# Expert outputs of four pairs combined on TensorE, scattered once per pair into one table

## The edit

The slots of the pairs get their tokens ahead of the loop. Four pairs form a gang. For each pair VectorE compares its 128 tokens with the tokens of its own and the later pairs of the gang and writes 0/1 matrices; TensorE multiplies the weighted rows of this and the earlier pairs of the gang by them, in a half-precision high and low part. A token's sum so appears at its last place in the gang. Rows that occur again later in the gang, and empty places, go to spare rows behind the table. Each pair has one scatter of 112 rows into the table `acc`, which takes over what `out` held before; a scatter waits for all four of the gang before it. `acc` is copied to `out` at the end. The loop over pairs also has two instead of three banks for the up products, and its steps are one pair later.

```diff
-        odd = nc.dram_tensor("odd", (T + CAP, D), F32, kind="Internal").ap()
+        acc = nc.dram_tensor("acc", (T + GANG * P, D), F32, kind="Internal").ap()
...
-            sp.dma_start(odd[0:T, :].rearrange("(b p) d -> p b d", p=P), zero[:, :].unsqueeze(1).broadcast_to([P, NB, D])).then_inc(zero_in, 16)
+            sp.dma_start(acc[T:T + GANG * P, :].rearrange("(b p) d -> p b d", p=P), zero[:, :].unsqueeze(1).broadcast_to([P, GANG, D])).then_inc(zero_in, 16)
...
+            for j in range(GANG):
+                sp.wait_ge(add_in[j], 16 * (NPAIR // GANG))
+            for k in range(4):
+                rows = slice(T // 4 * k, T // 4 * k + T // 4)
+                sp.dma_start(out[rows, :].rearrange("(p r) d -> p (r d)", p=P), acc[rows, :].rearrange("(p r) d -> p (r d)", p=P)).then_inc(sum_in, 16)
...
             for k in range(NPAIR):
-                for w, to in ((0, out), (1, odd)):
-                    rows = slice(LANE * w, LANE * w + CAP)
-                    pool.wait_ge(ys_ok, k + 1)
-                    at_least(pool, add_in[w], 16 * k)
-                    pool.indirect_dma_start(to[:, :], bass.IndirectOffsetOnAxis(ap=dst[:, 2 * k + w:2 * k + w + 1], axis=0),
-                                            ys[k % 3][rows, :], None, compute_op=ALU.add).then_inc(add_in[w], 16)
-            for w in range(2):
-                pool.wait_ge(add_in[w], 16 * NPAIR)
-            pool.dma_start(out[0:T, :], odd[0:T, :], accum_op=ALU.add, max_dma_last_dim=8192).then_inc(sum_in, 16)
+                j = k % GANG
+                pool.wait_ge(ys_ok, k + 1)
+                if j == 0 and k:
+                    for i in range(GANG):
+                        pool.wait_ge(add_in[i], 16 * (k // GANG))
+                pool.indirect_dma_start(acc[:, :], bass.IndirectOffsetOnAxis(ap=dst[0:USED, k:k + 1], axis=0),
+                                        ys[j][0:USED, :], None, compute_op=ALU.add).then_inc(add_in[j], 16)
...
+            for g in range(NPAIR // GANG):
+                act.wait_ge(row_mm, g + 1)
+                act.copy(tokrow[:, GANG * g:GANG * g + GANG, :], TB[g % 2][:, :].rearrange("p (k l) -> p k l", k=GANG)).then_inc(row_ok, 1)
             shared_rows(3)
...
+            def evac_z(k):
+                act.wait_ge(z_mm, k + 1)
+                at_least(act, add_in[k % GANG], 16 * (k // GANG))
+                act.copy(ys[k % GANG][:, :], ZB[k % 2][:, 0:D]).then_inc(ys_ok, 1)
...
+            def repeats(half):
...
+                for k in range(NPAIR // 2 * half, NPAIR // 2 * half + NPAIR // 2):
+                    later = tokrow[:, k:k + GANG - k % GANG, :].rearrange("p k l -> p (k l)")[:, LANE:]
...
+                    dve.tensor_scalar(sg[k % 2][:, 0:n // 2].bitcast(F16), later, tpair[:, k:k + 1], None, ALU.is_equal, ALU.add,
+                                      accum_out=again[:, k:k + 1]).then_inc(flag, 1)
...
+            def matches(k):
...
+                dve.tensor_scalar(same[g % 2][:, SAME[j]:SAME[j] + n], tokrow[:, k:k + GANG - j, :].rearrange("p k l -> p (k l)"),
+                                  tpair[:, k:k + 1], None, ALU.is_equal).then_inc(same_ok, 1)
 
             def weighted(k):
...
-                dve.tensor_scalar(ys[k % 3][:, :], YB[k % 2][:, 0:D], wpair[:, k:k + 1], None, ALU.mult).then_inc(ys_ok, 1)
+                dve.tensor_scalar(yw[k % YW][:, 0, :], YB[k % 2][:, 0:D], wpair[:, k:k + 1], None, ALU.mult).then_inc(yhi_ok, 1)
+                dve.wait_ge(yhi_ok, k + 1)
+                dve.scalar_tensor_tensor(out=yw[k % YW][:, 1, :], in0=YB[k % 2][:, 0:D], scalar=wpair[:, k:k + 1], in1=yw[k % YW][:, 0, :],
+                                         op0=ALU.mult, op1=ALU.subtract).then_inc(yw_ok, 1)
...
+                matches(k)
+                if k < 2:
+                    repeats(k)
+                if k == 1:
+                    destinations()
+                if k > 1:
                     weighted(k - 2)
...
+            def combine(k):
...
+                for i in range(j + 1):
+                    a = SAME[i] + (j - i) * P
+                    for half in range(2):
+                        ins = pe.matmul(ZB[k % 2][:, 0:D], same[g % 2][:, a:a + P], yw[(k - j + i) % YW][:, half, :],
+                                        start=(i + half == 0), stop=(i == j and half == 1))
+                ins.then_inc(z_mm, 1)
             for k in range(NPAIR):
...
                 pair_up(k)
                 if k == 0:
-                    tokens_weights()
-                    pair_turn(0)
-                    pair_down(0)
+                    slot_weights()
+                if k > 0:
+                    pair_turn(k - 1)
                 if k > 1:
-                    pair_turn(k - 1)
+                    pair_down(k - 2)
                 if k > 2:
-                    pair_down(k - 2)
+                    combine(k - 3)
```

More of the change, by code:

```diff
@@ L53 @@
 NPAIR, LANE = NE // 2, 64
+GANG = 4
+USED = LANE + CAP
 FIND = 8
@@ L691, in mixture @@
     ROW = D + NE
+    SAME = [sum(GANG - i for i in range(j)) * P for j in range(GANG + 1)]
+    YW = 5
     with ExitStack() as es:
@@ L734, in mixture @@
         gm, gif, *kp = (xbT[:, 1, i * NB * 8:(i + 1) * NB * 8].rearrange("p (b g) -> p b g", b=NB) for i in range(2 + TOPG))
-        pcol = sb("pcol", [CAP, 1])
-        twp = sb("twp", [P, 2, NE])
         wpair = sb("wpair", [P, NPAIR])
-        inv = sb("inv", [CAP, NE])
-        dst = sb("dst", [CAP, NE], U32)
+        tpair = sb("tpair", [P, NPAIR])
+        spare = sb("spare", [P, NPAIR])
+        again = sb("again", [P, NPAIR])
+        moved = sb("moved", [P, NPAIR])
+        limit = sb("limit", [P, 1])
+        lift = sb("lift", [P, 1])
+        dst = sb("dst", [P, NPAIR], U32)
+        ones = sb("ones", [P, P], F16)
+        same1 = sb("same1", [P, SAME[GANG]], F16)
+        same = WSD[:, :, :].rearrange("p c n -> p (c n)").bitcast(F16)[:, 0:SAME[GANG]], same1
+        tokrow = cum[:, 0:NPAIR * P].rearrange("p (k l) -> p k l", k=NPAIR)
+        spread = xbT[:, 0, 0:NPAIR * P // 2].bitcast(F16).rearrange("p (k l) -> p k l", k=NPAIR)
+        yw = [WSG[:, :, :, :].rearrange("p c a f -> p (c a f)")[:, 2 * D * i:2 * D * i + 2 * D].rearrange("p (a n) -> p a n", a=2) for i in range(YW)]
         sg = [sb(f"sg{i}", [P, 512]) for i in range(2)]
@@ L750, in mixture @@
         eaT = [acf[i][0:IH, 2 * INNER:2 * INNER + 2 * P].rearrange("p (m q) -> p m q", m=2) for i in range(2)]
-        ys = [acf[i // 2][:, 640 + D * (i % 2):640 + D * (i % 2) + D] for i in range(3)]
+        ys = [acf[i // 2][:, 640 + D * (i % 2):640 + D * (i % 2) + D] for i in range(GANG)]
         bank = [es.enter_context(nc.psum_tensor(f"mbank{i}", [P, 512], F32)) for i in range(8)]
@@ L756, in mixture @@
         XB = bank[5], bank[0], bank[6], bank[1]
-        EB, YB, ET = bank[0:3], bank[3:5], bank[5:7]
+        EB, YB, ET = bank[0:2], bank[3:5], bank[5:7]
+        ZB = bank[2], bank[7]
         mc_ok, mc2_ok = sem("mc_ok"), sem("mc2_ok")
@@ L767, in mixture @@
         ranks_ok, found_ok, toki_ok, xg_in = sem("ranks_ok"), sem("found_ok"), sem("toki_ok"), [sem(f"xg_in{r}") for r in range(R)]
-        tw_ok, tw_mm, tw48_ok, dst_ok = sem("tw_ok"), sem("tw_mm"), sem("tw48_ok"), sem("dst_ok")
+        tw_ok, tw_mm, dst_ok = sem("tw_ok"), sem("tw_mm"), sem("dst_ok")
         xb_mm, xb_ok = sem("xb_mm"), [sem("xb_ok_even"), sem("xb_ok_odd")]
@@ L774, in mixture @@
         eup_mm, es_ok, ea_ok, eaT_mm, eaT_ok, y_mm, ys_ok = (sem(n) for n in ("eup_mm", "es_ok", "ea_ok", "eaT_mm", "eaT_ok", "y_mm", "ys_ok"))
-        sum_in = sem("sum_in")
-        add_in = [sem("add_in_even"), sem("add_in_odd")]
+        sum_in, yw_ok = sem("sum_in"), sem("yw_ok")
+        add_in = [sem(f"add_in{j}") for j in range(GANG)]
+        tt_ok, tt_mm, tp_ok, spread_ok, row_mm, row_ok = (sem(n) for n in ("tt_ok", "tt_mm", "tp_ok", "spread_ok", "row_mm", "row_ok"))
+        flag, same_ok, yhi_ok, z_mm, lanes_ok = sem("flag"), sem("same_ok"), sem("yhi_ok"), sem("z_mm"), sem("lanes_ok")
         def product(c):
@@ L809, in _ @@
             sp.dma_start(out[T:T + CAP, :], zero[0:CAP, :]).then_inc(zero_in, 16)
-            sp.dma_start(odd[T:T + CAP, :], zero[0:CAP, :]).then_inc(zero_in, 16)
-            sp.dma_start(odd[0:T, :].rearrange("(b p) d -> p b d", p=P), zero[:, :].unsqueeze(1).broadcast_to([P, NB, D])).then_inc(zero_in, 16)
+            sp.dma_start(acc[T:T + GANG * P, :].rearrange("(b p) d -> p b d", p=P), zero[:, :].unsqueeze(1).broadcast_to([P, GANG, D])).then_inc(zero_in, 16)
             sp.wait_ge(wt_ok, 1)
@@ L818, in _ @@
                 sp.wait_ge(ro_ok, 4 * k + 4)
-                sp.dma_start(out[512 * k:512 * k + 512, :].rearrange("(b p) d -> p b d", p=P), X[:, 4 * k:4 * k + 4, :]).then_inc(ro_in, 16)
+                sp.dma_start(acc[512 * k:512 * k + 512, :].rearrange("(b p) d -> p b d", p=P), X[:, 4 * k:4 * k + 4, :]).then_inc(ro_in, 16)
             sp.wait_ge(ro_in, 16 * 4)
@@ L824, in _ @@
                 ring.load(sp, k)
```

(144 more changed lines are left out.)

## What the kernel has to compute

```python
slot = jnp.where(pos < C, flat_e * C + pos, E * C)          # C = 48 places per expert
buf = jnp.zeros((E * C + 1, h)).at[slot].set(x[tok_idx])
xb = buf[:E * C].reshape(E, C, h)
g, u = jnp.split(jnp.einsum('ech,ehf->ecf', xb, w_gate_up), 2, axis=-1)
yb = jnp.einsum('eci,eih->ech', silu(g) * u, w_down)
out = jnp.einsum('tk,tkh->th', topk_w, yflat[slot].reshape(T, K, h))   # yflat: yb's rows
out = out + silu(gs) * us @ ws_down                          # shared expert
return x + out
```

## The kernel as it stood

| what | value |
|---|---|
| median of three runs | 409.04 us (405.89 to 412.06) |
| the profiled execution's own time | 406.55 us |
| its span | 404.8 us |
| TensorE, matmuls, busy | 311.9 us (77%) |
| VectorE / ScalarE / GpSimd busy | 218.0 / 194.0 / 165.5 us |
| mean granted TensorE clock | 0.916 |
| VectorE, weighted eviction of a pair (L1116) | 0.484 us, x16 |
| ScalarE, a pass over 128x512 from PSUM (L384) | 0.600 us |
| TensorE in 370 to 380 us | busy 1.60 of 10 us |
| first scatter issued | 317.5 us |

### Profiler output for the unedited kernel

How to read it: one execution, slowest core, us unless ns; L and a number is a source line. 1 busy time by engine, 2 the same in 40 slices (tenths; PEclk the granted TensorE clock), 3 DMA queues, 4 the chain that set the end, 5 groups by cost and what they waited for, 6 DMA issues and landing times. The chain is left out here.

```text
span 404.8 us, 9209 instructions
## 1 busy us (share of the span) xinstructions
PE 311.9 (77%) x2986; PEld 209.2 (52%) x2986; DVE 218.0 (54%) x598; ACT 194.0 (48%) x370; POOL 165.5 (41%) x249
## 2 busy tenths in 40 slices
PE   0668999999999999999884879789888995864000
PEld 0446777767676777776562334546467442331000
DVE  4495777777776777777655358996114321111000
ACT  3136786777677776776663745432324221110000
POOL 4453444433344444332002002545872245777620
PEclk9986999999999999999997599999999999895555
DMA  6311114444355344432100361111337793222265
GB/s 186 133 33 35 36 52 116 126 123 117 107 135 140 102 129 127 130 73 86 42 2 0 132 225 71 28 52 59 98 101 220 219 274 52 24 28 27 25 111 105
DMA packets 35035, 39.27 MB, mean 97 GB/s; under 512 B 8032, under 2 KB 29120, under 8 KB 34752
## 3 DMA queue, kind: packets, MB, share of 16 engines
q1 hardware_dynamic: 24082, 21.55, 18.4%
q10 hardware_dynamic: 8030, 11.93, 10.4%
q0 software_dynamic: 2896, 5.44, 8.0%
HBM read 26.36 MB, written 10.32 MB: 91 GB/s over the span
## 5 line engine op out<-in xcount | busy, mean ns | idle before, releaser
L384 ACT ACTIVATE pw<-bank 128x512 f32<-128x512 f32 x128 | 76.7, 600 | 45.4 <-PE bank L615 34.2
L491 DVE TENSOR_REDUCE mx<-bank 128x4 f16<-128x512 f32 x128 | 87.2, 684 | 16.2 <-PE bank L591 15.4
L261 POOL TENSOR_TENSOR rot<-t 128x256 f32<-128x256 f32 x30 | 21.2, 726 | 93.3 <-DVE t L484 93.3
L604 PE MATMUL bank<-qst,kz 128*128 128x128 f16 x512 | 50.0, 221 | 4.0 <-DMA qst<-mxs 3.3
L591 PE MATMUL bank<-kz,qst 128*128 128x512 f16 x128 | 49.5, 388 | 1.5 <-issue 0.9
L604 PEld LDWEIGHTS bank<-qst,kz 128*128 128x128 f16 x512 | 37.4, 99 | 16.7 <-DMA qst<-mxs 5.3
L615 PE MATMUL bank<-pw,V 128*32 128x128 f32 x1024 | 34.7, 276 | 0.0
L893 POOL DMA_INDIRECT out<-ac,dst x16 | 21.7, 1355 | 27.4 <-DVE ac L1116 10.4
L1173 PE MATMUL mbank<-hT,WSG 128*128 128x512 f16 (+1 forms) x144 | 31.9, 379 | 0.0
L1116 DVE TENSOR_SCALAR ac<-mbank,wpair 128x256 f32<-128x256 f32 x16 | 7.7, 484 | 43.4 <-DMA odd<-ac,dst 40.5
L615 PEld LDWEIGHTS bank<-pw,V 128*32 128x32 f32 x1024 | 25.9, 109 | 9.0 <-issue 7.4
(11 more groups left out here) (174 smaller groups left out, 597.3 us busy)
## 6 DMA issues: line engine op xcount, KB each, us to landing
ring_gu<-in_L_ffn_w_gate_up ACTq DMA_DIRECT2D x20, 352.0 KB
kz<-kT SPq DMA_DIRECT2D x64, 64.0 KB, 2.0
ring_dn<-in_L_ffn_w_down ACTq DMA_DIRECT2D x10, 352.0 KB
ring_gu<-in_L_ffn_w_gate_up SPq DMA_DIRECT2D x8, 352.0 KB
X<-in_x SPq DMA_DIRECT2D x4, 512.0 KB, 7.4
table<-ac SPq DMA_DIRECT2D x8, 256.0 KB, 2.2
odd<-zero SPq DMA_DIRECT2D x1, 2048.0 KB, 7.2
out<-X SPq DMA_DIRECT2D x4, 512.0 KB
```

The lines of the kernel that those rows point to most:

```text
L261: eng.tensor_tensor(rot[:, part], t1[:, part], t2[:, part], ALU.add).then_inc(rot_ok[w], 1)
L384: act.activation(pw[g % 4][:, :], STB[g % 2][:, :], ACT.Exp, scale=SCALE).then_inc(exp_ok, 1)
L491: dve.tensor_reduce(mx[u // 2 % 2][:, u % 2:8:2], SB[u % 2][:, :].rearrange("p (j t) -> p j t", j=4), axis=AX.X, op=ALU.max, negate=True). ...
L604: ins = pe.matmul(STB[g % 2][:, j * P:j * P + P], kz[m.par][:, j, g, :], qst[m.par][:, g, :], start=True, stop=True)
```

## Measured

New time over old: 0.9688, so faster.

The changed kernel takes 394.26 us (median of four runs, 392.62 to 395.07) where the kernel before took 407.47 us beside it: 0.9688 of it, with a 95% interval of 0.9613 to 0.9763. Its profiled execution took 392.62 us; the span is 390.8 us instead of 404.8.

The account below looks back on a forecast made before the run. Scatters bound the old kernel where the change acts, then TensorE: 314 + 9 + 50 us, with 6 for the last eviction and scatter, gives 379. With a 10 us copy the span is about 394, hence 398 us, between 387 and 410.

Parts of the forecast that it names:

- Half as many scatters: Pair loop: half the scatters, four at a time; a gang takes about 11 us on GpSimd, 2.8 per pair.
- The strongest way to the other side: Scatters: 112 rows cost GpSimd 3.2 us, a gang 18, kernel ends near 420 us; slower by over 2% given 0.13.
- The closing step: After the loop: a plain copy neither reads nor adds to its target, so 10 us instead of 12.6.
- TensorE paces the loop: Pair loop: limit moves to TensorE, 2.55 us plus five 256-column matmuls at about 0.55; 3.1 per pair, 50 for sixteen.
- What is put ahead: Ahead of the pair loop: four ScalarE evictions of 0.6 us, so it starts near 314 us instead of 311.4.
- VectorE's comparisons: In the loop before the third pair: sixteen comparisons, about 9 us, of which TensorE waits for most.

## Review

### Why the prediction was right in direction and size, and where its sum was off

398 us with a range of 387 to 410 was forecast, and 394.26 us was measured: 0.973 and 0.969 of the kernel before. The main cause is two savings of nearly equal size: 6.9 us of the span because half as many scatters, net of what they cost ahead, let the closing step start earlier, and 7.1 us because that step became a plain copy issued by SyncE. The forecast had the first too large (9) and the second far too small (about 2).

- **Half as many scatters: right, and shown.** The forecast was that GpSimd's cost goes by the issue. Sixteen scatters of 112 rows took 1.472 us each, thirty-two of 48 rows 1.354. With each scatter split in two again, and all else left, the kernel went back to 405.06 us, 0.9975 of the kernel before. The waits for landings may have had a share as well: from the first scatter to the closing step that run took 62.4 us and the kernel before 70.6, with as many scatters. The strongest way to the other side, a cost in proportion to the rows (3.2 us for each), did not come about. The Trainium skill says in "DMA: Bandwidth & Descriptors", section "Anatomy of one DMA — SWDGE (gpsimd) path", that many descriptors can be emitted before their cost shows; this trace agrees, with 0.12 us for 64 rows more.
- **The closing step: the step that missed most.** A plain copy was put at 10 us instead of the accumulating DMA's 12.6, with about 4 us behind it as before; the sum left 15 us for the step (394 less 379). It took 9.7 us from the issue of the copies to the end of the span, where the accumulating DMA had taken 16.7. The copy was sized rightly: four copies issued by SyncE took 9.2 us from the first issue to the last landing. The term that failed is what follows: 0.5 us instead of about 4. Before, it was nearly all DRAIN, an instruction that stands at the end of every engine's program: GpSimd's took 3.7 us and started when its accumulating DMA had landed. With the copies on SyncE, GpSimd's DRAIN ran beside them. So of the 7.1 us 3.4 lie ahead of the last landing and 3.7 behind it. The plain copy alone, in the kernel before, took 8.1 us off (397.82 us); the accumulating DMA put back into the changed kernel cost some 5 us (398.59 us). In the forecast this part was worth about 2 us, in the trace it is 7.1 of 14.0.
- **TensorE paces the loop: right in kind, low in size.** 3.1 us per pair were forecast, 3.35 were measured: the up product had 1.33 us where 1.19 had been read from the trace, and the combination 0.33 to 0.98, 0.65 on average, instead of 0.55. A 256-column half-precision matmul cost 0.145 us and not half of a 512-column one's 0.222. With one matrix per pair the stretch from the first scatter to the copies fell from 50.1 to 46.0 us, and GpSimd's waits for rows in it from 11.5 to 6.3; its waits for the landing of the gang before stayed (11.1 and 11.8). The time fell by 2.9 us only, inside overlapping intervals, so that TensorE sets the pace is read from the traces and not shown by the time.
- **What is put ahead: too low, and partly left out.** The first up product was to end near 314 us and ended at 316.3. Besides ScalarE's evictions of the token rows, the trace shows the shared expert's last 24 matmuls at 6.53 us instead of 5.45, and GpSimd's last gather ended 1.75 us later. The 6.53 us belong to this one execution and not to the change: in another execution of the changed kernel the same matmuls took 5.21 us, and the first up product ended at 315.6. The slot weights were not in the sum at all: 2.81 us on TensorE, as much as tokens and weights together had taken before (2.82), since both are 24 matmuls at the same cost for half the columns.
- **VectorE's comparisons: right in length, wrong in price.** About 9 us were forecast, of which TensorE waits for most; VectorE held the chain for 9.1 us, but TensorE had up products to do. With the comparisons moved ahead of the loop the first combination came 3.2 us earlier in the trace, and the time (391.74 us, 0.9677) did not differ measurably from the changed kernel's. In the sum this was an error to the safe side: the forecast charged the 9 us and then all sixteen rounds, although three up products were done beside them.

Taken together the closing step was to be issued near 379 us and was issued at 381.1; the errors ahead of it nearly cancel. That is luck: the slot weights and the dearer rounds were missing, and work that ran beside the comparisons was counted twice. The error that is left is the closing step, about 5 us, and it lay on the cautious side.

Four things stay open. Which part of the 5.0 us by which the first up product ends later (316.3 instead of 311.4) is owed to which addition was not tried by itself. Nor was the change from three banks to two with the steps one pair later. How much of the 3.4 us won ahead of the last landing is owed to the copies being plain, how much to their number and how much to SyncE as their issuer is not shown, as these changed together. And the accumulating DMA brought back some 5 us in time where the trace shows 6 from issue to end; the intervals are too wide to say more.

### What to carry to other kernels

An indirect DMA costs GpSimd nearly the same for 48 rows as for 112, so count the issues and not the rows, and ask which work could merge two of them; here that merging had to be paid for with TensorE and VectorE work that was mostly hidden. Look at the closing step as a stage of its own: it stands alone on the path, and the plain copy alone, in the kernel before, took 8.1 us off, where the whole change took 13.2. Ask also what its engine still does when the data have landed: 3.7 us of GpSimd's DRAIN left the path when SyncE issued the last DMAs. When work is moved onto an engine that others wait for, price it by what these have left to do meanwhile, not by its length.

### What the runs showed of the hardware that was not expected

A GpSimd gather and a VectorE multiply each became longer beside work of the other engine, 2.39 us instead of 1.31 and 2.21 instead of 0.69. In the timeline of the changed kernel (start us, us, engine, line, what) the gather that starts 0.73 us into VectorE's 2.29 us of writing the spread tokens takes 2.39 us, and VectorE's multiply, which starts 0.36 us before that gather ends and runs beside GpSimd's multiply, takes 2.21 us.

```profile
287.69 0.96 POOL L894 DMA_INDIRECT xg<-table,toki  x1 [0.30 <-issue]
...
288.22 2.29 DVE L1137 TENSOR_TENSOR xbT<-identf,tpair 128x2048 f16<-128x2048 f32 x1
...
288.95 2.39 POOL L894 DMA_INDIRECT xg<-table,toki  x1 [0.31 <-issue]
...
290.98 2.21 DVE L1142 TENSOR_TENSOR ac<-ac,sg 128x512 f32<-128x512 f32 x1 [0.46 <-ACT ac L963]
...
291.36 1.27 POOL L884 TENSOR_TENSOR ac<-ac,sg 96x512 f32<-96x512 f32 x1
```

In the kernel before the same gather took 1.31 us and the same multiply 0.69. Two more runs with this order show 2.39 and 2.22 us again. The 1.31 us are not undisturbed either: in the kernel before all gathers but the first (1.24) took 0.94 to 0.98 us with VectorE idle beside them, and 1.29 to 1.36 beside a VectorE multiply of 0.69. The longer gather is 1.08 of the 1.75 us by which GpSimd's last gather ends later. The Trainium skill says in "SBUF — State Buffer", section "Who interferes with whom", that a VectorE operation with two inputs in SBUF contends with a GpSimd operation that reads SBUF. The multiply beside GpSimd's multiply agrees with it. The Trainium skill also infers there that a `tensor_tensor` leaves descriptor generation alone; the gather's 2.39 us here do not fit that, and the measurement decides.

TensorE's clock also showed itself, in the changed kernel's table by stage (length, busy us of PE, PEld, DVE, ACT and POOL, then the granted clock, the DMA share and GB/s). After a stretch with 0.70 of 2 us busy it was granted half its full clock, 1.2 GHz, for the next 2 us, and full clock again by 308. The shared expert's last matmuls, which took 6.53 us, lie there.

```profile
302.00:304.00 2.00, 0.70 (x2) 0.38 (x3) 0.00 (x0) 1.68 (x5) 1.58 (x3) 0.87 0.03 9
304.00:306.00 2.00, 2.00 (x6) 1.59 (x6) 0.00 (x0) 0.86 (x2) 0.00 (x0) 0.50 0.77 238
...
308.00:310.00 2.00, 2.00 (x11) 1.75 (x10) 0.00 (x0) 0.74 (x2) 0.83 (x2) 1.00 0.85 287
```

Another execution of the changed kernel was busy for 0.00 of the same 2 us and kept its full clock, and these matmuls took 5.21 us:

```profile
302.00:304.00 2.00, 0.00 (x1) 0.01 (x1) 0.00 (x0) 1.29 (x4) 2.00 (x4) 1.00 0.24 74
304.00:306.00 2.00, 1.90 (x8) 1.46 (x9) 0.00 (x0) 1.50 (x3) 0.35 (x1) 1.00 0.36 122
```

With each scatter split in two the clock did fall again, to 0.50 after 0.39 of 2 us busy, and they took 6.54 us. So the fall comes in some executions and not in others, and the traces do not show what decides it.
